# Turning a normed tile by 32x32 blocks and DRAM in place of TensorE, and score products side by side on four PSUM banks

## The chip, the core and the metric

The kernel runs on one core of one Trainium2 chip. The core has five engines that run side by side and meet by semaphores: PE (TensorE, matrix products), ACT (ScalarE), DVE (VectorE), POOL (GpSimd) and SP, which here only issues DMAs. The metric is device time in microseconds (us) of one execution.

## What is computed

64 independent graphs of 256 nodes with 256 features go through four graph-attention layers. Each layer ends in a residual and a layernorm. In short, per graph:

```python
x = norm(x + relu(softmax(mask(leaky(x W1 (x W2)^T))) @ (x W3)))        # layer 0
x = norm(x + elu(softmax(mask(leaky(s1 + s2^T))) @ (x W)))              # layer 1
h = relu(x mlp1 + b1); h = elu(gat(h, no mask, W_fc, a_fc)) + h         # layer 2
h = relu(h mlp2 + b2); h = elu(gat(h, adj, W_hand, a_hand)) + h
x = norm(x + relu(h))
x = norm(x + (4 heads of masked attention of x) @ wo^T + bo)            # layer 3
```

"gat" is an attention whose score is leaky(f1 + f2^T) of two columns of the projected input. All is float32.

## The kernel before

A matrix product of two float32 operands is made of three products of the faster fp32r kind: each operand is held as a high part and a low part, and high*low, low*high and high*high are summed (`product3`, L304). So each activation that feeds a product is first copied as its high part, by ACT, and then its low part is the whole less the high part, by DVE or by POOL. A product of a 256x256 activation with 256 columns of weights is twelve matmuls of 128x256.

The work on one graph is cut into named steps per engine (PE has 29: `g0`, `h0`, `s0`, `a0` of layer 0, `x0`, `h1`, `f1`, `a1` of layer 1, and so on). The table `ORDERS` gives for each engine the order of its steps in a round, and for each step its stage: in round k, step `name:s` works on graph k - s. With stages 0 to 9, about ten graphs are in flight, each at another place. An engine runs its steps strictly in the order of the table, round after round (`run`, L35), and a step begins with waits on semaphores that other engines' steps count up. So one late step holds all that stands behind it on its engine. There are 73 rounds; the first ones lack the late stages (the opening), the last ones the early stages (the closing).

PSUM has 8 banks. `enter(b, ...)` makes a PE step wait until the former tenant of bank b has been read out.

Three things that the change touches:

- **Turning a tile.** The normed output of a layer (xn, nodes on partitions) must be turned (features on partitions) before the next layer's products. Before the change this is done by PE for all of layers 1, 2 and 3: four transpositions of 128x128 into a PSUM bank (`transposes`, L314; steps `x0`, `x1`, `x3`), then ACT copies the high part (L560) and DVE takes the low part out of PSUM (L808). The attention matrices are turned in another way: DVE turns each 32x32 block (`turn`, L878), SP writes the tile to DRAM and reads it back in four pieces so that the blocks come to their places (L252, L261), ACT copies the high part and POOL takes the low part (L1159).
- **Scores of layer 3.** Steps `s40` and `s42` make the scores of heads 0 and 1 and of heads 2 and 3, both into banks 7 and 6 (L510), so `s42` stands after `w2` and `v2`, when DVE has read the first scores (L1109). These matmuls use 64 rows of the array.
- **Spare products.** `keep_busy` (L551) issues matmuls whose result nobody reads, ahead of certain steps of the opening and the closing: 335 of them, 95 by `SPARE_OPENING`, 52 by `SPARE_FILLING` and 188 by `SPARE_CLOSING`.

Steps that the prediction names, with their lines: on DVE `x40`, `x42` turn two heads' attention each (L1124), `p40` to `p43` take reciprocals (L1118), `i2`, `n2`, `j2` are layer 2's elu and residual (L1015, L1011, L1020), `ag0` ends layer 0's statistics (L889); on POOL `d40` to `d43` and `p40` to `p43` normalise one head each (L1227, L1234), `v0` and `n0` make layer 0's rstd and normed tile (L1163 to L1171), `m3` is a low part (L1159); on PE `h3`, `m2`, `k4` are products of twelve matmuls and `f3` is two small transpositions (L320); on ACT `u3`, `k4`, `p3`, `t1`, `t0`, `n2`, `o2`, `x0`, `p40`, `p41` are copies, biases and exponentials.

## Time and profile before

| | us |
|---|---|
| median of 3 runs | 2618.84 (2617.55 to 2623.7) |
| the profiled execution | 2616.98 |
| its span, first to last instruction | 2615.2 |
| PE busy | 2525.4 (97% of the span), 21399 matmuls |
| DVE busy | 2251.1 (86%) |
| ACT busy | 1968.4 (75%) |
| POOL busy | 1913.2 (73%) |
| DMA engines | 41.5% of their time in the hardware queue, 325.54 MB |
| mean granted TensorE clock | 0.988 |

The shares are averages over the opening, the steady rounds and the closing. Matmuls overlap one another, so what a group of them costs is read from the start of its first to the start of the next group's first, not from their durations. The same holds, by some 0.08 us an instruction, for DVE and ACT.

### The profile page before, as it was taken

The page shows a single profiled execution, that of the slowest core. Times are in us where ns is not written, and L with a number is a line of the kernel's source. Part 1 is how long each engine was busy: PE and PEld are TensorE (multiplying, and loading weights), DVE is VectorE, ACT ScalarE, POOL GpSimd, SP SyncE. Part 2 cuts the span into 40 slices and gives each one's busy share as a digit, 9 for nine tenths or more (in the row PEclk, how much of TensorE's full clock was granted, in tenths as well). Part 3 has the DMA queues.
Part 4 walks back from the last instruction along what each step waited for, and adds up shares of the span by engine and source line. Part 5 has one row for each costly group of instructions (what it writes and reads, how often), then busy time and mean ns, then how long its engine had stood idle before and what let it go on. Part 6 is the DMA issues. An engine that isn't in the chain of part 4 may idle for free. (4 is left out here: it accounts for less than half of the span.)

```text
span 2615.2 us, 64667 instructions
## 1 busy us (share of the span) xinstructions
PE 2525.4 (97%) x21399; PEld 2411.0 (92%) x21399; DVE 2251.1 (86%) x6252; ACT 1968.4 (75%) x4737; POOL 1913.2 (73%) x2439
## 2 busy tenths in 40 slices
PE   6899999999999999999999999999999999999886
PEld 5789999999999999999999999999999999999874
DVE  2478999899999998999999999999989999998874
ACT  2468877887887788778778877877887788787652
POOL 2457877877787877778787777878777787877543
PEclk8899999999999999999999999999999999999998
DMA  4214444444444444444444444344444444443333
GB/s 141 67 52 128 129 142 130 126 139 130 136 123 145 127 126 142 129 138 121 145 126 130 139 134 133 124 142 128 131 134 136 132 128 141 128 132 110 105 106 89
DMA packets 317115, 329.67 MB, mean 126 GB/s; under 512 B 35313, under 2 KB 248689, under 8 KB 316785
## 3 DMA queue, kind: packets, MB, share of 16 engines
q1 hardware_dynamic: 316784, 325.54, 41.5%
q8 instruction: 174, 2.85, 0.5%
q14 instruction: 157, 1.28, 0.2%
HBM read 174.41 MB, written 150.99 MB: 124 GB/s over the span
## 5 line engine op out<-in xcount | busy, mean ns | idle before, releaser
L1234 POOL TENSOR_TENSOR p<-p,rd 128x512 f32<-128x512 f32 x256 | 343.1, 1350 | 5.5
L1159 POOL TENSOR_TENSOR proT_lo<-sco,proT_hi 128x512 fp32r<-128x512 f32 x128 | 165.8, 1295 | 159.7 <-ACT proT_hi L560 159.7
L1171 POOL TENSOR_SCALAR xn<-act,nmean,rstd 128x256 f32<-128x256 f32 x384 | 237.1, 627 | 47.7 <-DVE act L1075 35.3
L786 ACT ACTIVATE p<-p,nmx 128x256 f32<-128x256 f32 x512 | 253.0, 496 | 10.9 <-DVE nmx L1109 10.9
L573 ACT ACTIVATE sco<-sco,nmax 128x256 f32<-128x256 f32 x384 | 192.6, 502 | 40.9 <-DVE nmax L872 36.1
L1181 POOL TENSOR_TENSOR act<-act,x 128x512 f32<-128x512 f32 x64 | 82.9, 1295 | 167.8 <-ACT act L623 167.8
L1109 DVE CUSTOM_DVE_ANT_0 p<-ps,mask 128x256 f32<-128x256 f32 x512 | 188.3, 414 | 15.4 <-PE ps L510 14.0
L872 DVE CUSTOM_DVE_ANT_0 sco<-ps,mask 128x256 f32<-128x256 f32 x384 | 144.9, 414 | 53.2 <-ACT ps L563 41.2
L808 DVE TENSOR_TENSOR xnT_lo<-ps,xnT_hi 128x512 fp32r<-128x512 f32 x192 | 129.7, 675 | 61.0 <-ACT xnT_hi L560 61.0
L1166 POOL TENSOR_TENSOR rstd<-vare,mhalf 128x2 f32<-128x2 f32 x256 | 178.1, 696 | 0.0
L1124 DVE STREAM_TRANSPOSE p<-p 128x1024 f32<-128x1024 f32 x128 | 158.6, 1239 | 18.0 <-POOL p L1234 17.7
L721 ACT ACTIVATE o3T<-ps,b2m 128x256 f32<-128x256 f32 x128 | 53.8, 471 | 152.5 <-PE ps L304 152.5
L1159 POOL TENSOR_TENSOR o1Tp_lo<-o1T,o1Tp_hi 128x1024 fp32r<-128x1024 f32 x64 | 153.7, 2402 | 13.3 <-ACT o1Tp_hi L560 11.1
L304 PE MATMUL ps<-h_lo,proT_hi 128*128 128x256 f32 x512 | 152.2, 297 | 11.0 <-POOL proT_lo L1159 6.8
L304 PE MATMUL ps<-xnT_lo,w_mlp_hi 128*128 128x256 f32 x512 | 150.6, 294 | 5.4 <-DVE w_fc_lo L820 2.6
L422 PE MATMUL ps<-w_fc_lo,o1Tp_hi 128*128 128x258 f32 x512 | 150.7, 294 | 3.2 <-DVE hfc_lo L975 2.7
L304 PE MATMUL ps<-o2T_lo,w_mlp_hi 128*128 128x256 f32 x512 | 145.5, 284 | 6.4 <-DVE act L949 6.4
L304 PE MATMUL ps<-pfcp_lo,hfc_hi 128*128 128x256 f32 x512 | 149.6, 292 | 0.0
L1159 POOL TENSOR_TENSOR pfcp_lo<-pfcp,pfcp_hi 128x512 fp32r<-128x512 f32 x64 | 83.1, 1298 | 87.2 <-ACT pfcp_hi L560 87.2
L423 PE MATMUL ps<-w_fc_hi,o1Tp_hi 128*128 128x256 f32 x512 | 145.6, 284 | 0.0
L422 PE MATMUL ps<-w_fc_hi,o1Tp_lo 128*128 128x258 f32 x512 | 145.4, 284 | 0.0
L304 PE MATMUL ps<-h_hi,proT_lo 128*128 128x256 f32 x512 | 145.0, 283 | 0.0
(240 smaller groups left out, 12396.6 us busy)
## 6 DMA issues: line engine op xcount, KB each, us to landing
scratch<-p SPq DMA_DIRECT2D x128, 512.0 KB, 3.0
p4T<-scratch SPq DMA_DIRECT2D x512, 128.0 KB, 3.5
scratch_pro<-act SPq DMA_DIRECT2D x192, 256.0 KB, 2.3
sco<-scratch_pro SPq DMA_DIRECT2D x768, 64.0 KB, 1.9
x0Tp<-in_xT SPq DMA_DIRECT2D x64, 256.0 KB, 2.6
x<-in_x SPq DMA_DIRECT2D x64, 256.0 KB, 2.8
scratch_o<-sco SPq DMA_DIRECT2D x64, 256.0 KB, 2.1
o3r<-scratch_o SPq DMA_DIRECT2D x256, 64.0 KB, 2.5
```

The costliest lines, as they stand in the source:

```text
L304: ins = nc.tensor.matmul(dst(m), lhs[a][:, k, (off + m) * P:(off + m + 1) * P], rhs[b][:, k, :], start=(k == 0 and i == 0), stop=(k == kt ...
L422: nc.tensor.matmul(ps[:, 4, 0:C2], lhs, WP["fc"][b][:, k, 0:C2], start=(k == 0 and i == 0), stop=(k == HT - 1 and i == 2))
L423: ins = nc.tensor.matmul(ps[:, 5, 0:C], lhs, WP["fc"][b][:, k, C2:], start=(k == 0 and i == 0), stop=(k == HT - 1 and i == 2))
L573: ins = nc.scalar.activation(sco[i][:, :, m, :], sco[i][:, :, m, :], ACT.Exp, scale=-1.0, bias=nmax[i][:, m:m + 1], accum_out=den[i][:, m: ...
L786: ins = nc.scalar.activation(rows_, rows_, ACT.Exp, scale=-1.0, bias=nmx4[:, h, m:m + 1], accum_out=den4[:, h, m:m + 1])
L872: ins = V.tensor_tensor_reduce(sco[i][:, :, m, :], whole(m), by_tiles(mask16[:, m, :]), -1.0, BIG, ALU.add, ALU.min, nmax[i][:, m:m + 1])
L1109: ins = V.tensor_tensor_reduce(p4v[h // 2][:, h % 2, m, :, :, :].rearrange("p w b j -> p w (b j)"), bank[7 - h % 2][:, m, :].rearrange("p ...
L1124: V.transpose(p4[c][:, :, :], p4[c][:, :, :]).then_inc(S["p4x"], 1)
L1159: return G.tensor_tensor(lo, whole, hi.bitcast(fp32), ALU.subtract)
L1166: G.tensor_tensor(rstd[i][:, :], vare[i][:, :], mhalf[:, :], ALU.pow).then_inc(s_rs, 1)
L1171: ins = G.tensor_scalar(xn[:, m, :], y[:, m, :], nmean[i][:, m:m + 1], rstd[i][:, m:m + 1], ALU.add, ALU.mult)
L1234: G.tensor_tensor(rows_, rows_, rd4[:, h, :].unsqueeze(2).unsqueeze(3).broadcast_to([P, NT, QUADS, CT * QP]), ALU.mult).then_inc(S["p4n"], 1)
```

## The change

The title names two edits; the code has more. Layer 1's normed tile is no longer turned by PE: PE's step `x1` is gone. DVE's `x1` now turns the 32x32 blocks of xn1 into `act[1]`; SP's new steps `u1` and `j1` write it to a new DRAM buffer and read it back in four pieces into a new tile `xr`; ACT's `x1` copies the high part from `xr`; POOL's new step `w1` takes the low part, which DVE did. So that the blocks fit, xn1 is stored by column halves, and DVE's `z3`, which reads it, is two instructions in place of one. The four heads' scores go to banks 7, 6, 0 and 1, so `s40` and `s42` can stand in a row. Layer 0's `g0`, `h0`, `s0` wait for bank 0 by `enter`. The small tiles `dent` and `rdb` share `lrow`. The spare products are all gone. The tables of all five engines are new.

```diff
 ORDERS = {
...
-    "pe": "x0:2 d2:5 v4:7 n2:4 s40:7 w2:5 v2:5 s42:7 a1:3 h1:2 c2:4 g0:0 a0:1 a3:6 f1:2 r2:4 h0:0 m3:5 s0:0 x1:3 f2:4 a4:7 x3:6 m2:3 y4:7 h3:5 q4:6 k4:6 f3:5",
+    "pe": "a0:2 a3:7 f1:3 r2:5 h0:1 m3:6 a4:8 s0:1 x3:7 f2:5 y4:8 q4:7 h3:6 m2:4 k4:7 f3:6 x0:2 v4:7 n2:4 d2:5 s40:7 s42:7 v2:5 w2:5 a1:3 h1:2 c2:4 g0:0",
...
 }
-SPARE_OPENING = "h0:0:4 s0:0:3 g0:1:17 a0:0:7 h0:1:4 s0:1:4 x0:0:4 h1:0:15 h0:2:3 s0:2:3 x0:1:4 h0:3:3 s0:3:3 m2:0:16 a1:1:5"
-SPARE_FILLING = "r2:0:5 s0:4:3 m2:1:2 d2:0:11 m2:2:2 f3:0:29"
-SPARE_CLOSING = "m3:-5:2 x1:-3:2 a3:-5:2 m3:-4:2 x1:-2:2 a3:-4:11 x1:-1:2 r2:-1:6 m3:-2:7 s40:-3:3 a3:-2:17 m3:-1:17 s40:-2:3 s42:-2:5 a3:-1:19 a4:-2:25 s40:-1:1 s42:-1:5 a4:-1:52 y4:-1:5"
...
+    SCORE_BANKS = (7, 6, 0, 1)
...
-        xn1 = [sb(f"xn1_{i}", [P, NT, C]) for i in range(3)]
+        xn1 = [sb(f"xn1_{i}", [P, CT, NT, P]) for i in range(3)]
...
-        dent = sb("dent", [P, N // QP, QP])
+        dent = lrow[:, :].rearrange("p (c j) -> p c j", j=QP)
+        rdb = lrow
         rdc = sb("rdc", [P, N // QP])
-        rdb = sb("rdb", [P, N])
+        xr = sb("xr", [P, CT, NT, P])
...
+            def xn_out(t):
+                sp.wait_ge(S["xn1_x"], t + 1)
+                wait(sp, S["xn1_dma"], back(t - 1))
+                sp.dma_start(scratch_xn.rearrange("p w n -> p (w n)"), flat(act[1])).then_inc(S["xn1_dma"], 16)
+
+            def xn_in(t):
+                sp.wait_ge(S["xn1_dma"], sent(t))
+                wait(sp, S["xnT1"], t)
+                rows_ = xr[:, :, :, :].rearrange("p b a n -> p (b a n)").rearrange("p (q n) -> p q n", q=QUADS)
+                for w in range(QUADS):
+                    sp.dma_start(rows_[w * QP:(w + 1) * QP, :, :], scratch_xn[:, w, :].rearrange("(q j) n -> j q n", q=QUADS)).then_inc(S["xn1_dma"], 16)
...
-            def x1_(t):
-                pe.wait_ge(S["xn1"], t + 1)
-                enter(3, "xnT1", t + 1)
-                transposes(bank[3], xn1[t % 3]).then_inc(S["xnT1_mm"], 1)
...
-                            ins = nc.tensor.matmul(bank[7 - g % 2][:, m, :], qT[a][rows_, g // 2, m * P:(m + 1) * P], by_quads(kT[b][rows_, g // 2, :]),
+                            ins = nc.tensor.matmul(bank[SCORE_BANKS[g]][:, m, :], qT[a][rows_, g // 2, m * P:(m + 1) * P], by_quads(kT[b][rows_, g // 2, :]),
...
-            def keep_busy(name, t):
-
-                b, count = spare.get((name, t), (0, 0))
-                for _ in range(count):
-                    nc.tensor.matmul(ps[:, b, 0:N], WP["W3"][0][:, 0, 0:P], WP["W3"][0][:, 1, :], start=True, stop=True)
...
             def x1_(t):
-                ac.wait_ge(S["xnT1_mm"], t + 1)
+                ac.wait_ge(S["xn1_dma"], back(t))
                 renew("o1_mm", 2 * t + 2)
-                copy(xnT[1][0][:, :, :], bank[3]).then_inc(S["xnT1h"], 1)
+                high_of_turned(xnT[1], xr).then_inc(S["xnT1h"], 1)
...
             def t1(t):
                 dv.wait_ge(S["pro1"], t + 1)
-                wait(dv, S["xn1"], t)
-                turn(1).then_inc(S["pro1_x"], 1)
+                wait(dv, S["xn1_dma"], sent(t - 1))
+                turn(1, sco[1]).then_inc(S["pro1_x"], 1)
...
             def x1_(t):
-                dv.wait_ge(S["xnT1h"], t + 1)
-                low_part(xnT[1], bank[3]).then_inc(S["xnT1"], 1)
+                dv.wait_ge(S["xn1"], t + 1)
+                turn(1, xn1[t % 3]).then_inc(S["xn1_x"], 1)
...
             def z3(t):
                 dv.wait_ge(S["r3"], t + 1)
-                V.scalar_tensor_tensor(act[2][:, :, :], act[2][:, :, :], 0.0, xn1[t % 3][:, :, :], ALU.max, ALU.add).then_inc(S["y2"], 1)
+                for m in range(NT):
+                    row = tiles_of(act[2])[:, m]
+                    ins = V.scalar_tensor_tensor(row, row, 0.0, xn1[t % 3][:, :, m, :], ALU.max, ALU.add)
+                ins.then_inc(S["y2"], 1)
...
+            def w1(t):
+                po.wait_ge(S["xnT1h"], t + 1)
+                low_of_turned(xnT[1], xr).then_inc(S["xnT1"], 1)
```

**PE, where layer 1's tile was turned.** In a steady round before, PE has these rows between `s0` and `m2`: `x1` (xn_2 is one of the three xn1 tiles), `f2`, `a4`, `x3`:

```order
L304 MATMUL ps<-x0Tp_hi,gT_hi 128x256
L314 MATMUL ps<-ident,xn_2 128x128 x4
L320 MATMUL ps<-ident,cols 128x128 x4
L536 MATMUL ps<-p4T,v 64x256 x8
L314 MATMUL ps<-ident,xn_1 128x128 x4
L304 MATMUL ps<-xnT_lo,w_mlp_hi 128x256
```

After the change PE has at this place `x3` and `f2`, then `y4`:

```order
L309 MATMUL ps<-x0Tp_hi,gT_hi 128x256
L319 MATMUL ps<-ident,xn_1 128x128 x4
L325 MATMUL ps<-ident,cols 128x128 x4
L309 MATMUL ps<-w_woT_lo,o4T_hi 128x256
```

`x1` has left, and `a4` (L536, now L538) has moved ahead of `s0`. Further on, `h3` is followed by `m2`, `k4` and `f3`, where it was followed by `q4`, `k4` and `f3`.

**POOL, where the four heads are normalised.** Before, the rows of one round from `o2`'s low part on (p4_0 holds heads 0 and 1, p4_1 heads 2 and 3):

```order
L1159 TENSOR_TENSOR o1Tp_lo<-o1T1,o1Tp_hi 128x1024
L1227 TENSOR_TENSOR rd4<-some3,den4 128x2
L1159 TENSOR_TENSOR gT_lo<-sco0,gT_hi 128x512
L1234 TENSOR_TENSOR p4_0<-p4_0,rd4 128x2x4x64
L1227 TENSOR_TENSOR rd4<-some3,den4 128x2
L1234 TENSOR_TENSOR p4_0<-p4_0,rd4 128x2x4x64
L1159 TENSOR_TENSOR proT3_lo<-sco2,proT3_hi 128x512
L1227 TENSOR_TENSOR rd4<-some3,den4 128x2 x2
L1234 TENSOR_TENSOR p4_1<-p4_1,rd4 128x2x4x64 x2
```

After:

```order
L1157 TENSOR_TENSOR gT_lo<-sco0,gT_hi 128x512
L1157 TENSOR_TENSOR o1Tp_lo<-o1T0,o1Tp_hi 128x1024
L1225 TENSOR_TENSOR rd4<-some3,den4 128x2 x2
L1232 TENSOR_TENSOR p4_0<-p4_0,rd4 128x2x4x64 x2
L1225 TENSOR_TENSOR rd4<-some3,den4 128x2
L1232 TENSOR_TENSOR p4_1<-p4_1,rd4 128x2x4x64
L1225 TENSOR_TENSOR rd4<-some3,den4 128x2
L1232 TENSOR_TENSOR p4_1<-p4_1,rd4 128x2x4x64
L1157 TENSOR_TENSOR proT3_lo<-sco2,proT3_hi 128x512
```

Head 0's product (`p40`) now stands behind head 1's denominator (`d41`), where it stood ahead of it.

**DVE, from the turn of heads 0 and 1 on.** Before, behind it come one reciprocal, layer 1's clamp, another reciprocal and the elu of layer 1:

```order
L1124 STREAM_TRANSPOSE p4_0<-p4_0 128x1024
L1118 RECIPROCAL den4<-den4 128x2
L954 TENSOR_SCALAR act1<-act1 128x512
L1046 RECIPROCAL rden2<-den2 128x2
L949 SCALAR_TENSOR_TENSOR act1<-ps,rden1,act1 128x256 x2
```

After:

```order
L1122 STREAM_TRANSPOSE p4_0<-p4_0 128x1024
L1006 TENSOR_SCALAR ex2<-ex2 128x1024
L1116 RECIPROCAL den4<-den4 128x2
L949 TENSOR_SCALAR act1<-act1 128x512
L1010 SCALAR_TENSOR_TENSOR att<-att,o1T0 128x1024
L944 SCALAR_TENSOR_TENSOR act1<-ps,rden1,act1 128x256 x2
L923 COPY cols1<-ps 128x4
L803 TENSOR_TENSOR h1_lo<-ps,h1_hi 128x512
```

`n2` (ex2), `i2` (att) and `h1` stood ahead of this turn and now stand behind it. Between it and `ag0` there also come, new in this stretch, `e1` (two masks), `x1` (the new turn), `o3` and `a4`.

## Rows read from the trace of the kernel before

**Rows 1.** Busy time by stretch; columns: stretch, length, PE, PEld, DVE, ACT, POOL, PEclk, DMA, GB/s.

```profile
0.00:178.00 178.00, 137.74 (x943) 131.25 (x944) 85.69 (x209) 72.65 (x160) 66.17 (x79) 0.88 0.29 93
214.00:2344.70 2130.70, 2130.47 (x18370) 2044.04 (x18370) 1938.81 (x5433) 1717.62 (x4146) 1678.47 (x2127) 1.00 0.44 133
2344.70:2616.00 271.30, 222.22 (x1796) 202.02 (x1794) 195.97 (x523) 148.83 (x361) 143.28 (x206) 0.96 0.35 105
```

**Rows 2.** PE timeline (start us, us, instruction), step g0 of graphs 7 and 63.

```profile
214.07 0.28 PE L304 MATMUL ps<-x0Tp_lo,A_hi 128*128 128x256 f32 x1
...
2344.72 0.28 PE L304 MATMUL ps<-x0Tp_lo,A_hi 128*128 128x256 f32 x1
```

**Rows 3.** PE timeline, step x1 and the next step's start.

```profile
2281.71 0.60 PE L314 MATMUL ps<-ident,xn 128*128 128x128 f32 x4
2282.14 0.60 PE L320 MATMUL ps<-ident,cols 128*128 128x128 f32 x4
```

**Rows 4.** PE timeline, from the last matmul of n2 into s40.

```profile
2295.80 0.28 PE L304 MATMUL ps<-xnT_hi,w_mlp_hi 128*128 128x256 f32 x1
2296.01 0.39 PE L510 MATMUL ps<-kT_lo,qT_hi 64*128 64x256 f32 x2
2296.23 0.28 PE L510 MATMUL ps<-kT_hi,qT_lo 64*128 64x256 f32 x2
```

**Rows 5.** Groups of DVE by line and shape: count, busy us, mean ns, idle before.

```profile
L872 DVE CUSTOM_DVE_ANT_0 sco<-ps,mask 128x256 f32<-128x256 f32 x384 | 144.9, 414 | 53.2 <-ACT ps L563 41.2 <-DMA scratch_o<-sco 11.9
L878 DVE STREAM_TRANSPOSE act<-sco 128x512 f32<-128x512 f32 x192 | 132.2, 689 | 7.4 <-ACT sco L573 7.4
L808 DVE TENSOR_TENSOR xnT_lo<-ps,xnT_hi 128x512 fp32r<-128x512 f32 x192 | 129.7, 675 | 61.0 <-ACT xnT_hi L560 61.0
```

**Rows 6.** Page, part 5: POOL's low parts of turned tiles.

```profile
L1159 POOL TENSOR_TENSOR proT_lo<-sco,proT_hi 128x512 fp32r<-128x512 f32 x128 | 165.8, 1295 | 159.7 <-ACT proT_hi L560 159.7
```

**Rows 7.** Page, part 6: DMA issues, count, KB each, us to landing.

```profile
scratch_pro<-act SPq DMA_DIRECT2D x192, 256.0 KB, 2.3
sco<-scratch_pro SPq DMA_DIRECT2D x768, 64.0 KB, 1.9
```

**Rows 8.** DVE timeline of one steady round, i2, n2, x40, g0, ag0.

```profile
1122.84 1.22 DVE L1015 SCALAR_TENSOR_TENSOR att<-att,o1T 128x1024 f32<-128x1024 f32 x1
1123.98 0.69 DVE L1011 TENSOR_SCALAR ex<-ex 128x1024 f32<-128x1024 f32 x1
...
1125.60 1.25 DVE L1124 STREAM_TRANSPOSE p<-p 128x1024 f32<-128x1024 f32 x1 [0.20 <-POOL p L1234]
...
1130.39 0.69 DVE L808 TENSOR_TENSOR gT_lo<-ps,gT_hi 128x512 fp32r<-128x512 f32 x1 [0.34 <-ACT gT_hi L560]
...
1139.98 0.25 DVE L889 BATCH_NORM_AGGREGATE mv<-stat 128x2 f32<-128x6 f32 x2
```

**Rows 9.** POOL timeline of that round: p40, d42 and d43, p42 and p43, v3, v0.

```profile
1121.88 1.04 POOL L1234 TENSOR_TENSOR p<-p,rd 128x512 f32<-128x512 f32 x1
...
1126.78 0.53 POOL L1227 TENSOR_TENSOR rd<-some,den 128x2 f32<-128x2 f32 x2
1127.27 3.02 POOL L1234 TENSOR_TENSOR p<-p,rd 128x512 f32<-128x512 f32 x2
...
1139.39 0.19 POOL L1163 TENSOR_TENSOR vare<-mv,eps 128x2 f32<-128x2 f32 x1 [0.47 <-DVE mv L889]
...
1141.63 0.20 POOL L1163 TENSOR_TENSOR vare<-mv,eps 128x2 f32<-128x2 f32 x1
```

**Rows 10.** ACT timeline of that round: u3, n2, end of p41.

```profile
1112.47 0.81 ACT L563 ACTIVATE ps<-ps,cols 128x256 f32<-128x256 f32 x2 [0.22 <-PE ps L320]
...
1116.12 0.84 ACT L668 ACTIVATE o1T<-ps,w_b 128x256 f32<-128x256 f32 x2 [0.33 <-PE ps L304]
...
1120.83 0.19 ACT L786 ACTIVATION_READ_ACCUMULATOR p<-p,nmx 128x1 f32 x1
```

**Rows 11.** PE timeline, spare products in the opening.

```profile
19.51 0.84 PE L551 MATMUL ps<-w_W_hi 128*128 128x256 f32 x3
```

More of the change, by code:

```diff
@@ L8, with run @@
 ORDERS = {
[5 rows of a table removed]
[L14 to L28 removed]
[5 rows of a table added]
+}
 def parse(text):
     return [(name, int(stage)) for name, stage in (x.split(":") for x in text.split())]
[L35 removed]
+def run(engine, steps, B, before={}):
     order = parse(ORDERS[engine])
@@ L689, in f2 @@
                 wait(ac, S["d2_mm"], t)
+                wait(ac, S["att"], t)
                 leaky(lrow[:, :], ps[:, 4, 0:N], fmax[:, 0:1]).then_inc(S["lrow"], 1)
```

79 lines of the change are left out of this document (38 added, 41 removed), and 8 rows, old and new, of the table ORDERS.

## The prediction, as it was made

> **What bounds the kernel now.** I read the busy times by stretch first [rows 1]: between 214.0 and 2344.7 us PE is busy for 2130.47 of 2130.70 us, at full granted clock; DVE has 1938.81, ACT 1717.62, POOL 1678.47. The reader is to see that PE has no gap there, so that a round lasts as long as PE's instructions in it. Then the starts of `g0` of graphs 7 and 63 [rows 2]: (2344.72 − 214.07) / 56 = 38.05 us a round. By the same 56, DVE has 34.6 us of work a round, ACT 30.7, POOL 30.0; and a matmul takes 2130.47 / 18370 = 0.116 us of PE from start to start, twelve of them 1.39 us. The opening (214 us) and the closing (2616 − 2344.7 = 271 us) are not full: PE is busy for 137.74 of the first 178 us at clock 0.88, and for 222.22 of the last 271.30 at 0.96. Last come the timelines of DVE, POOL and ACT in one round [rows 8 to 10], for what stands between a wait and its release.
>
> **What PE gives back.** `x1` goes: its four transpositions start at 2281.71 and the next step at 2282.14 [rows 3], 0.43 us a round. The score steps in a row: a change from 128x256 products to the 64-row ones of `s40` costs 2296.01 − 2295.80 = 0.21 us where the normal pitch is 0.12 [rows 1, 4], an extra 0.1, and the two-fold group inside stands at 0.22 for two. With `s40` and `s42` in a row one entry and one exit of the four go. I take 0.2 us for each, 0.4 together; bounds 0 (the extra follows the tile, not the shape) and 0.4. So PE's sum falls from 38.05 to 37.2 us. Were nothing else in the way, that is 56 × 0.85 = 47 us. The steady stretch has no spare products to lose; those stood in the ends.
>
> **What the others get, in one round.** DVE: the low part of `x1` cost 675 ns, a turn costs 689 [rows 5], so ±0; `z3` as two instructions is one fixed part more, some 0.08 as the overlap of neighbours (1.22 against a pitch of 1.14, [rows 8]); total 34.7. ACT: one copy for another, 30.7; it now waits at `x1` for the read-back, with `f2`, `q4` and `w2` queued behind. POOL: `w1` is a low part like those of 1295 ns [rows 6], 31.3; queued behind it are `k4`, `w2`, `l0`. DVE's `x1` waits for POOL's `n1` one stage before, ahead of `h0`, `ag3`, `r2`. DMA: 256 KB out in 2.3 us and four pieces of 64 KB in, 1.9 us [rows 7], beside a mean share of 0.44, which has room; SP's `j1` waits 2.3 us for `u1` to land, and holds `o1`, `lt`, `st`, `lx`, whose users stand rounds away by their stages. By these sums every engine stays below 37.2, and the forecast would be faster. What speaks against it is order.
>
> **A ring of waits.** I followed the new tables from step to step: who must wait for whom between one round and the same step in the next. The heaviest closed chain is this: DVE's turn of heads 0 and 1 (`x40`), then DVE in its own order to `ag0`; POOL `v0`, `n0`, `m3`; PE `h3`, `m2`, `k4`, `f3`; ACT from `u3` to `p41`; DVE's reciprocal; POOL `d41`, `p40`, `p41`; DVE `x40` of the next round. Nothing on it waits for PE's total, so the round can't be shorter than its sum:
> - DVE: from `x40` at 1125.60 to the end of `ag0` at 1139.98 + 0.25 = 1140.23 is 14.63, less the 0.34 wait in it, 14.29 [rows 8]. Behind `x40` the new table adds: `n2` 0.61 (0.69 less 0.08 overlap), `i2` 1.14, `h1` 0.6 (the low part, 0.69 in rows 8), `e1` two masks of 414 less 80 ns, 0.67 [rows 5], three more of 0.6 (`x1`'s turn, `o3`'s turn, `a4`, the first two of 689 ns), `z3`'s 0.08. That is 4.9: DVE 19.2.
> - POOL: `v0` and `n0`, sized by one such pair, 1141.63 − 1139.39 = 2.24 [rows 9]; `m3` 1.30 [rows 6]: 3.5.
> - PE: 36 products of 0.116, 4.2, and `f3` up to its first bank 0.4: 4.6.
> - ACT: from 1112.47 to 1120.83 + 0.19 = 1121.02, 8.55, less the 0.33 wait [rows 10]: 8.2.
> - DVE's reciprocal 0.15; POOL `d41` 0.25 (half of 0.53) and two products at 1.04, 2.3 [rows 9]; hand-offs, six of some 0.05 (an estimate): 0.3.
> Sum 19.2 + 3.5 + 4.6 + 8.2 + 0.15 + 2.3 + 0.3 = 38.25. What fixed parts still overlap at the seams takes it to 37.8. Upward: the two products of rows 9 take 3.02 us, not 2.08, when DVE runs beside them: 39.2. In the new order `p40` waits behind `d41` and then `p40` and `p41` stand in a row with `x40` behind them, so that all of it counts. I take 38.2: DVE stands waiting for just these products, so that little runs beside them. PE, 37.2 of work in 38.2, then waits about 1 us a round, ahead of `h3` for `m3`'s low part. Steady stretch: 56 × (38.2 − 38.05) = +8 us. The gain of 47 has gone into that wait.
>
> The products' price is what rows 9 show as 1.04 or 1.51 us. The Trainium skill, "SBUF — State Buffer", section "Who interferes with whom", says that a DVE instruction with two SBUF inputs, or in a two-port mode, shuts out a GpSimd instruction that reads SBUF for its whole length. By that rule the products run at their short time while DVE waits, which is the low end, and at the long one if its score steps or a masked sum still stand beside them, the 39.2.
>
> The turn itself: by rows 3 and 5 PE's way costs 0.43 us of the bound engine, and DVE pays the same by either. The Trainium skill, "VectorE: DVE Perf Modes", section "Rules for kernel authors", advises TensorE for a full 128x128 transposition where PSUM will do, since VectorE turns only blocks of 32x32. By that rule the change should lose; by rows 3 it wins 24 us of the 47. No row decides it, since the rule does not weigh which engine is full.
>
> **The two ends.** A graph's way gets longer: before, x1 was 0.43 + a copy of some 0.6 + 0.68, say 1.7 us; now 0.69 + 2.3 + 1.9 + 0.6 + 1.3 = 6.8 us [rows 5 to 7]. In the ends, where a graph's own latency counts, up to +5 in each; in a pipeline part of it hides: +5 together, bounds 0 and +10. The spare products go, about 335 in the three tables; they stood in gaps, so their own 335 × 0.12 = 40 us is worth at most 10 to the path. But they kept PE's clock: at the lower level (2.4 to 1.2 GHz) a product takes 0.21 us (0.84 for three with the last one's tail, [rows 11]) against 0.116, +0.095 each. The ends have about 943 + 1796 − 335 = 2400 real products [rows 1]; if all ran at the lower level, +228 us, of which much falls in gaps. The mean clock of the ends is already 0.88 and 0.96 with spares. I take one in fifteen more of them on the path, +15; bounds −10 and +40.
>
> **The sum.** The profiled execution took 2616.98 us (its span 2615.2 and 1.8 around it); 2617.0 + 8 + 5 + 15 = 2645. The median of the three is 1.9 us above that execution, so 2645 to 2647; I say 2646. Its own range, from 37.95 to 38.45 us a round and the ends' bounds narrowed: 2628 to 2664.
>
> **The rivals.**
> - *PE stays the bound at 37.2 us.* The ring would have to be a microsecond shorter than I add it up: overlap at every seam, and the DVE stretch shorter because instructions in my 14.29 us moved out of it too. For it: every engine's busy sum is below 37.2 and PE filled its rounds completely before. Against: the terms are measured ones. Time: 2617 − 47 + 5 + 15 + 2 = 2592.
> - *The ring at 37.85.* 56 × −0.2 = −11, ends +18: 2626, no change that can be told.
> - *The ring at 39, products held at 1.5 us.* The place is POOL's `p40` and `p41`, the price 0.47 us each; it decides once DVE's two-input work falls beside them. 56 × 0.9 = +50, ends +18: 2687. For it: the 3.02 of rows 9. Against: DVE should be standing at `x40`.
> - *The detour comes too late,* so that the copy at ACT's `x1`, and with it `w1` and PE's `m2`, hold the round. SP has 15 issue steps in a row, and if `j1` lags, `m2` waits. The time is like my forecast with the wait at another place, 38.0 to 38.6: 2650. A form in which the change doesn't do what it says: PE's saving is hidden where the extra at `s40` follows the 64-row tile and not the change of shape: then PE stands at 37.6 and 2592 + 22 = 2614.
>
> **How the numbers follow.** 0.48 for the forecast, 0.18 for PE at 37.2 (0.02 of it at 37.6), 0.16 for the ring at 37.85, 0.13 for 39, 0.05 for the late detour. Three runs of before lie within 0.23%, so about 0.3%, 8 us, is what can be told from no change. Faster: 0.18 and a part of the 37.85 case, 0.2. Same (2611 to 2627): 0.16. Slower: 0.64. The range leaves out most of the first case's fast half and the worst of the 39 case: 2596 to 2682.
>
> **What would show it.** Right: `g0` to `g0` about 38.2; PE's share of the steady stretch 97%, with its gap ahead of `h3`, released by POOL's proT low part; DVE's gap ahead of the turn of p4_0, released by POOL's product; the products near 1.04 us; a lower clock in the first 178 and the last 270 us; both ends longer by 5 to 15. Wrong: a PE without gaps and 37.2 a round; a gap ahead of `m2` released by `w1`; an interval of `s40` to the step behind `s42` without the 0.4 less; the ends' clock unchanged without the spares. The forecast stands or falls with whether the ring's 38.2 is above or below PE's 37.2; an error of 1 us in 38 turns its sign.

## The result, and the profile after

The changed kernel takes 2687.47 us (median of four runs, 2677.14 to 2690.14), the one before 2618.2 on the same chip: 1.0256 times, with the interval 1.0229 to 1.0284. The profiled execution took 2690.14, its span is 2688.3 us. The page of the profile, parts 1 and 2:

```profile
PE 2509.2 (93%) x20808; PEld 2377.0 (88%) x20808; DVE 2250.1 (84%) x6316; ACT 1951.2 (73%) x4737; POOL 1967.9 (73%) x2503
PEclk8889999999999999999999999999999999999986
```

The busy times by stretch (columns as in [rows 1]), which answer to [rows 1], and PE's timeline at `g0` of graphs 7 and 63, which answers to [rows 2]:

```profile
0.00:178.00 178.00, 112.61 (x690) 106.01 (x690) 79.20 (x194) 65.07 (x144) 62.21 (x78) 0.84 0.30 97
230.00:2413.00 2183.00, 2144.51 (x18147) 2040.36 (x18146) 1940.71 (x5492) 1700.42 (x4145) 1722.22 (x2183) 1.00 0.48 143
2413.00:2688.00 275.00, 204.28 (x1592) 184.26 (x1590) 191.85 (x527) 147.24 (x360) 150.90 (x207) 0.89 0.37 108
```

```profile
230.04 0.28 PE L309 MATMUL ps<-x0Tp_lo,A_hi 128*128 128x256 f32 x1
...
2412.96 0.28 PE L309 MATMUL ps<-x0Tp_lo,A_hi 128*128 128x256 f32 x1
```

A round lasts (2412.96 − 230.04) / 56 = 38.98 us where it lasted 38.05: +52 us. The opening is 16 us longer, the closing 5: +21. Together that is the span's +73. PE is idle for 38.5 us of the steady stretch, where it had no gap; DVE, ACT and POOL did about as much work a round as before. So no engine's sum of work sets the round; something makes the engines wait for one another.

Is it the forecast's ring? The timelines of POOL and PE at `m3` and `h3`:

```profile
1179.88 1.31 POOL L1157 TENSOR_TENSOR o3Tp_lo<-o3T,o3Tp_hi 128x512 fp32r<-128x512 f32 x1
```

```profile
1180.99 0.28 PE L309 MATMUL ps<-xnT_hi,w_wqT_hi 128*128 128x256 f32 x1
1181.24 0.39 PE L309 MATMUL ps<-w_hand_lo,o3Tp_hi 128*128 128x258 f32 x1
```

The low part ends at 1181.19 and `h3` starts 0.05 us later; in all 36 rounds from 600 to 1980 us it starts 0.05 to 0.08 us after that end, where before there was 0.9 us between. The other hand-overs of the ring are as tight in these rounds (medians): `v0` starts 0.08 us after `ag0`'s end, `u3` 0.04 after the matmuls that it reads, `m2` 0.08 after `o2`, `x40` 0.03 after POOL's product. In the kernel before, `v0` came 1.4 us after `ag0`. The ring is there. The rest of it in that round, on ACT, POOL and DVE (they answer to [rows 8 to 10]):

```profile
1186.03 0.81 ACT L557 ACTIVATE ps<-ps,cols 128x256 f32<-128x256 f32 x2
1187.41 0.63 ACT L554 ACTIVATE proT_hi<-sco 128x512 fp32r<-128x512 f32 x1 [0.57 <-DMA sco<-scratch_pro]
...
1188.74 0.63 ACT L554 ACTIVATE gT_hi<-sco 128x512 fp32r<-128x512 f32 x1
...
1191.11 1.06 ACT L554 ACTIVATE o1Tp_hi<-o1T 128x1024 fp32r<-128x1024 f32 x1
```

```profile
1192.24 2.41 POOL L1157 TENSOR_TENSOR o1Tp_lo<-o1T,o1Tp_hi 128x1024 fp32r<-128x1024 f32 x1 [0.83 <-ACT o1Tp_hi L554]
1194.60 0.49 POOL L1225 TENSOR_TENSOR rd<-some,den 128x2 f32<-128x2 f32 x2
1195.04 2.04 POOL L1232 TENSOR_TENSOR p<-p,rd 128x512 f32<-128x512 f32 x2
```

```profile
1158.49 1.25 DVE L1122 STREAM_TRANSPOSE p<-p 128x1024 f32<-128x1024 f32 x1
...
1177.31 0.23 DVE L884 BATCH_NORM_AGGREGATE mv<-stat 128x2 f32<-128x6 f32 x2
...
1197.12 1.25 DVE L1122 STREAM_TRANSPOSE p<-p 128x1024 f32<-128x1024 f32 x1
```

So: DVE from `x40` to `ag0`, POOL to `m3`'s end (22.7 us), PE to what `u3` reads, ACT from `u3` by `t1` and `t0` to `o2`, POOL `m2`, `d40`, `d41`, `p40`, `p41`, and `x40` again. Two things stand in it that the forecast hadn't: ACT waits there for a DMA, and the way from ACT back to `x40` leads over POOL's `m2`, not over ACT's `p41`. In this round the wait is `t1`'s, 0.57 us for layer 1's read-back. Over the 36 rounds `t1` waits in 8, 2.9 us in all; far more comes from `t0`, which waits for layer 0's read-back in 22 rounds, up to 1.8 us. It delays what stands behind it on ACT: `o2`, the ring's next link, and `n2`, which frees the bank that PE's `s42` needs (waits of ACT, then of PE; us in total, times, longest):

```profile
ACT gT_hi L554 <- DMA sco<-scratch_pro: 14.7, 22, 1.8
```

```profile
PE ps L512 <- ACT o1T L662: 9.6, 13, 1.5
PE ps L309 <- POOL xnT_lo L1157: 4.5, 8, 0.9
PE ps L538 <- DMA p4T<-scratch: 3.3, 8, 0.8
```

Why the read-back is late shows the chain of waits in the next round, and with it ACT's timeline: layer 0's write to DRAM takes 4.1 us to land, and `t0` waits 0.42 us behind the read-back.

```profile
1220.33 4.10 DMA scratch_pro<-act
...
1225.75 2.06 DMA sco<-scratch_pro
```

```profile
1227.83 0.63 ACT L554 ACTIVATE gT_hi<-sco 128x512 fp32r<-128x512 f32 x1 [0.42 <-DMA sco<-scratch_pro]
```

The page's part 6 (DMA issues, KB each, us to landing), after; [rows 7] have 2.3 for the first of these:

```profile
scratch_pro<-act SPq DMA_DIRECT2D x192, 256.0 KB, 3.0
...
x<-in_x SPq DMA_DIRECT2D x64, 256.0 KB, 4.0
scratch_o<-sco SPq DMA_DIRECT2D x64, 256.0 KB, 4.1
```

The same page before:

```profile
x<-in_x SPq DMA_DIRECT2D x64, 256.0 KB, 2.8
scratch_o<-sco SPq DMA_DIRECT2D x64, 256.0 KB, 2.1
```

SP's timeline (start, us of issue), after, suggests a reason, which e16 and e18 test below: six transfers of 256 KB are issued within 3 us, and layer 0's write (1181.20) is the last of them. Before, the same six lie over 10 us:

```profile
1178.34 0.34 SPq L245 DMA_DIRECT2D scratch_pro<-act  x1
1178.73 0.42 SPq L228 DMA_DIRECT2D x0Tp<-in_xT  x1
1179.19 0.91 SPq L238 DMA_DIRECT2D out<-xn  x1
1180.15 0.47 SPq L234 DMA_DIRECT2D x<-in_x  x1
1180.72 0.37 SPq L272 DMA_DIRECT2D scratch_o<-sco  x1
1181.20 0.40 SPq L245 DMA_DIRECT2D scratch_pro<-act  x1
1181.64 5.56 SPq L254 DMA_DIRECT2D sco<-scratch_pro  x8
```

```profile
1101.90 0.35 SPq L235 DMA_DIRECT2D x0Tp<-in_xT  x1
1105.73 0.40 SPq L245 DMA_DIRECT2D out<-xn  x1
1106.23 1.38 SPq L252 DMA_DIRECT2D scratch_pro<-act  x1
...
1111.15 0.38 SPq L267 DMA_DIRECT2D scratch_o<-sco  x1
1111.63 0.38 SPq L252 DMA_DIRECT2D scratch_pro<-act  x1
1112.05 0.45 SPq L241 DMA_DIRECT2D x<-in_x  x1
```

Layer 0's write, taken by itself, lands in 4.1 us (median of the 36 rounds) where it took 2.07.

### The profile page after: what moved, and what is told of

Read it like the earlier page. It is cut to its first block, busy times and chain, and to the rows that moved or that the text cites. A ratio compares the mean times of both kernels' runs of the same rounds, so it can differ in the third digit from the quotient of the medians.

```text
span 2688.3 us, 64123 instructions
## 1 busy us (share of the span) xinstructions
PE 2509.2 (93%) x20808; PEld 2377.0 (88%) x20808; DVE 2250.1 (84%) x6316; ACT 1951.2 (73%) x4737; POOL 1967.9 (73%) x2503
## 4 chain that ended last, share of the span: by engine, by line
PE 28%; DVE 17%; DMA 16%; POOL 12%; ACT 10%; issue 6%; SPq 5%; ACTq 0%; DVEq 0%; POOLq 0%
PE ps L309 19%; DMA scratch_pro<-act 6%; POOL p L1232 6%; DMA sco<-scratch_pro 3%; ACT p L781 3%; DVE p L1122 3%; POOL act L1190 2%; ACT sco L567 2%; PE ps L425 2%; PE ps L424 2%; PE ps L538 2%; DMA scratch_xn<-act 2%; DVE stat L878 2%; SPq L254 2%; DMA p4T<-scratch 2%
## 5 line engine op out<-in xcount | busy, mean ns | idle before, releaser
L1232 POOL TENSOR_TENSOR p<-p,rd 128x512 f32<-128x512 f32 x256 | 316.8, 1248 | 10.0
L1169 POOL TENSOR_SCALAR xn<-act,nmean,rstd 128x256 f32<-128x256 f32 x384 | 212.9, 565 | 133.0 <-DVE act L1072 109.8
L1161 POOL TENSOR_TENSOR vare<-mv,eps 128x2 f32<-128x2 f32 x256 | 55.6, 217 | 296.4 <-DVE mv L884 296.4
L1107 DVE CUSTOM_DVE_ANT_0 p<-ps,mask 128x256 f32<-128x256 f32 x512 | 182.9, 412 | 2.7 <-PE ps L512 2.6
L873 DVE STREAM_TRANSPOSE act<-sco 128x512 f32<-128x512 f32 x192 | 132.9, 692 | 36.7 <-ACT sco L567 35.2
L538 PE MATMUL ps<-p4T,v 128*64 128x256 f32 x1024 | 132.3, 396 | 22.8 <-DMA p4T<-scratch 22.6
L554 ACT ACTIVATE gT_hi<-ps 128x512 fp32r<-128x512 f32 x64 | 38.4, 600 | 153.8 <-PE ps L309 153.8
L1190 POOL TENSOR_TENSOR act<-act,xn 128x512 f32<-128x512 f32 x64 | 140.4, 2193 | 10.5 <-DVE act L944 10.5
L309 PE MATMUL ps<-h_hi,proT_hi 128*128 128x256 f32 x512 | 146.6, 286 | 0.0
```

The source lines that it names most:

```text
L309: ins = nc.tensor.matmul(dst(m), lhs[a][:, k, (off + m) * P:(off + m + 1) * P], rhs[b][:, k, :], start=(k == 0 and i == 0), stop=(k == kt ...
L538: ins = nc.tensor.matmul(bank[6][g * HD:(g + 1) * HD, c, :], v4[:, k, h * HD:(h + 1) * HD], p4Tv[:, c, g, k, :, :, :], start=(k == 0), sto ...
L1107: ins = V.tensor_tensor_reduce(p4v[h // 2][:, h % 2, m, :, :, :].rearrange("p w b j -> p w (b j)"), bank[SCORE_BANKS[h]][:, m, :].rearrang ...
L1169: ins = G.tensor_scalar(xn[:, m], y[:, m], nmean[i][:, m:m + 1], rstd[i][:, m:m + 1], ALU.add, ALU.mult)
L1190: G.tensor_tensor(act[1][:, :, :], act[1][:, :, :], xn0[t % 2][:, :, :], ALU.add).then_inc(S["y1"], 1)
L1232: G.tensor_tensor(rows_, rows_, rd4[:, h, :].unsqueeze(2).unsqueeze(3).broadcast_to([P, NT, QUADS, CT * QP]), ALU.mult).then_inc(S["p4n"], 1)
```

## The experiments

Times are medians; each ratio is to the kernel before on the same chip. "Round" is (`g0` of graph 63 − `g0` of graph 7) / 56. Unless said otherwise an edit is made in the kernel after the change, and a diff shows its main lines only, cut short with "...". Kernels without a trip leave out that part of the computation: the readers wait for DVE's turn instead and read what lies in the tile.

### The suspects of the forecast

**e1_no_trip.** Layer 1's trip left out; ACT's copy and POOL's low part read xn1 as it is.

```diff
-"sp": "i42:8 u1:4 j1:4 o1:3 ..."
+"sp": "i42:8 o1:3 ..."
-                ac.wait_ge(S["xn1_dma"], back(t))
+                ac.wait_ge(S["xn1_x"], t + 1)
-                high_of_turned(xnT[1], xr)
+                high_of_turned(xnT[1], xn1[t % 3])
```

> The changed kernel without the DRAM round trip of layer 1's tile: DVE turns the blocks as before into act1, but ScalarE and GpSimd read the tile xn1 itself in its place (the four pieces are not moved across partitions, so the values are another matrix), and SyncE's steps u1 and j1 are gone. Every engine's order and count of instructions is otherwise that of the changed kernel. The changed kernel took 2687 us and 39.0 us a round. Theory of the trips (the 39.0 is made of DRAM transfers in SyncE's queue, the new ones and those that are late behind them): the round falls to 38.2 or below, 2630 to 2645 us in all. Theory of the ring of computing engines (DVE, GpSimd, PE, ScalarE, no transfer in it; 38.2 as I added it up, 39.0 if its terms were sized too low): 39.0 stays, 2680 to 2687 us.

Measured: 2666.47, 1.0178 [1.0162, 1.0195]; round 38.72, opening 223.6.

**e2_trip_unread.** The trip stays, but ACT's `x1` neither waits for it nor reads what it brings, and POOL's `w1` doesn't read it either.

```diff
-                ac.wait_ge(S["xn1_dma"], back(t))
-                high_of_turned(xnT[1], xr)
+                high_of_turned(xnT[1], xn1[t % 3])
```

> The changed kernel with the whole round trip (u1 and j1 in SyncE's queue, all five transfers), but nobody waits for its landing except SyncE's own queue: ScalarE and GpSimd read xn1 itself as soon as DVE's turn is done (another matrix as input). It parts the trip into its two costs. If the cost is the way of the tile through DRAM (step m2 late on PE), this kernel is as fast as the one without the trip. If it is what stands behind u1 and j1 in SyncE's queue and the load of the transfers, it stays near 2687 us and 39.0 us a round. The ring theory expects 2680 to 2687 too.

Measured: 2678.86, 1.0228 [1.0213, 1.0243]; round 38.88.

Both times lie between the two that each text had stated. The trip costs 21 us of 69. Nine go when nobody waits for it, twelve more when its five DMAs are gone; the nine alone are hardly clear of noise, since the interval of e2 and that of the change overlap. The trip is no more than a third of the loss.

**e3_p40_first.** Head 0's product ahead of head 1's denominator.

```diff
-"po": "... d40:7 d41:7 p40:7 p41:7 ..."
+"po": "... d40:7 p40:7 d41:7 p41:7 ..."
```

> The changed kernel with GpSimd's product of head 0 (p40) ahead of head 1's denominator (d41), as the kernel before has it; nothing else. Ring theory: one product of 1.0 us leaves the chain of waits, the round falls by 0.5 to 1.0 us, 2635 to 2660 us. Trips theory: within 0.2 us a round, 2680 to 2695 us.

Measured: 2686.67, 1.0259 [1.0244, 1.0275]; round 39.03. No change: POOL comes to `d40` late, from `m2`, so `d41` is no longer waited for, and the sum of the four is the same in any order. With this the forecast's last link, ACT's `p41` and DVE's reciprocal, falls: by the ring as it was added up, the swap gives back 0.5 to 1.0 us a round.

**e4_spares** gives the spare products back to the kernel after (opening and filling as before, the closing's last six entries); **e5_before_nospares** takes them from the kernel before.

```diff
+SPARE_CLOSING = "a3:-1:19 a4:-2:25 s40:-1:1 s42:-1:5 a4:-1:52 y4:-1:5"         (e4)
-SPARE_OPENING = "h0:0:4 s0:0:3 ..."                                            (e5)
+SPARE_OPENING = SPARE_FILLING = SPARE_CLOSING = ""
```

> The changed kernel with the spare products back in the opening and filling (as in the kernel before, bank 4 and 6) and with 107 of those of the closing (bank 5; the earlier ones of the closing would meet a bank in use). Steady rounds unchanged at 39.0. Theory that the clock of the ends was lost with the spares: the ends (505 us together, against 484.5 in the kernel before) get 8 to 20 us shorter, 2668 to 2680 us, with a granted clock of the first 178 us nearer 0.88 than 0.84. Theory that the ends are longer by the longer way of a graph alone: no gain, 2687 us or some us more.

> The kernel before without its spare products, nothing else. Theory of the forecast (the spares kept PE's clock in the ends): 10 to 20 us slower, 2628 to 2638, with the granted clock of the first 178 us near 0.84 and of the closing near 0.89, as in the changed kernel. By the run with spares in the changed kernel (6 us) rather 2622 to 2630. If the spares do nothing: 2616 to 2620.

Measured: e4 2680.8, 1.0241 [1.022, 1.0262], granted clock 0.86 in the first 178 us and 0.91 in the last 275 us. e5 2622.02, 1.0021 [1.001, 1.0032], clock 0.86 and 0.87 (0.88 and 0.96 with spares, [rows 1]). In the kernel before, the spares are worth 5.5 us, not 15. In the kernel after, e4's median is 7 us lower, but the intervals overlap.

**e6_row.** The kernel before with only `s40` and `s42` in a row, on four banks; DVE's `s42`, `s43` move too.

```diff
-"pe": "... n2:4 s40:7 w2:5 v2:5 s42:7 ..."
+"pe": "... n2:4 s40:7 s42:7 w2:5 v2:5 ..."
-"dv": "v2:5 p41:7 s42:7 s43:7 i2:5 ... s40:6 rb2:4 s41:6 x0:1 p40:6 i1:2"
+"dv": "v2:5 p41:7 i2:5 ... s40:6 rb2:4 s41:6 s42:6 x0:1 p40:6 s43:6 i1:2"
```

> The kernel before with the score steps in a row alone: s42 right behind s40, the heads in banks 7, 6, 0 and 1, layer 0's steps waiting for bank 0 by enter, DVE's s42 and s43 moved to where p40 stands; of the spare products of the closing 107 stay (bank 5). Layer 1's tile is turned by PE as before. PE's sum falls by 0.4 us a round by the forecast's price (22 us in all, 2596 us). But bank 1 is filled by n2 just ahead, so s42 may wait for ScalarE to read it: then 38.0 to 38.1 a round and 2612 to 2625 us, the saving hidden.

Measured: 2702.57, 1.0331 [1.031, 1.0352]; round 39.45. Slower than the whole change. DVE's groups here (count, busy us, mean ns, idle before):

```profile
L1018 DVE SCALAR_TENSOR_TENSOR att<-att,o1T 128x1024 f32<-128x1024 f32 x64 | 114.0, 1781 | 67.7 <-ACT ex L708 67.7
L1014 DVE TENSOR_SCALAR ex<-ex 128x1024 f32<-128x1024 f32 x64 | 108.9, 1701 | 0.0
```

In the kernel before these two take 1.25 and 0.75 us in the mean. With `s42` and `s43` gone from ahead of them they take 0.5 and 0.95 us more: in all 35 rounds from 600 to 1980 us the first stands beside a product of POOL's (0.7 us of overlap) and the second beside the low part of POOL's `t3` (1.2 us). Neither time that was expected came. So this run doesn't show the row's saving: the new order has its own price.

### Places in the ring

**e7_i40_first.** SP reads heads 0 and 1 back before heads 2 and 3 go out. **e8_no_heads_trip.** The four heads' trips left out; `a4` waits for the turn alone.

```diff
-"sp": "... o40:7 i5:6 o42:7 i40:7"                                             (e7)
+"sp": "... o40:7 i5:6 i40:7 o42:7"
-                    pe.wait_ge(p4_dma[c], back(t))                             (e8)
+                    pe.wait_ge(S["p4x"], 2 * t + c + 1)
```

> The changed kernel with one swap in SyncE's table: i40 (read-back of heads 0 and 1, four pieces) ahead of o42 (write of heads 2 and 3), where it stood behind it. By the first four runs the ring of computing engines is out (a product less in it moved nothing) and the new trip of layer 1's tile is 21 of the 69 us. Theory now: the round is a ring that runs through the old DRAM trips too (heads' trip, PE a4, layer 0's scores and their trip, ScalarE, heads again); i40's four issues then stand between the landing of o42 and i42. The swap takes their 1.8 us out of the ring, part of which another chain gives back: 38.4 to 38.6 us a round instead of 39.0, 2655 to 2670 us. If no DRAM trip of the heads is in the ring: 39.0 and 2680 to 2690; if i40 ahead only makes o42 later by its issues, slower than 2690.

> The changed kernel without the heads' DRAM round trip (o40, i40, o42, i42 gone; PE's a4 multiplies by what lies in its tile since the start, as soon as DVE's turn is done, so the heads' outputs are left out of the computation in effect). It takes half of the bytes off the DMA queues and eight issues off SyncE. Theory of the ring through the heads' trip: the round falls to 37.5 to 38.3 us, 2600 to 2645 us. If the ring runs through other things, 38.7 to 39.0 stays, 2670 to 2687.

Measured: e7 2677.94, 1.0233 [1.0212, 1.0255], round 38.79. e8 2664.93 (2660.67 to 2680.98), 1.021 [1.0173, 1.0247], round 38.72. e7 is not clear of no change: its interval overlaps that of the change. In e8 the median is 22 us lower, with a spread of 20. The heads' trips are 2 of the 4.5 MB that all trips of a graph move, and without them the round gives back only 0.26 of its 0.93 us, less than its text had forecast for a ring through these trips: bytes alone aren't it.

**e10_i2_early.** DVE's `i2` ahead of `p43`, so that no POOL product stands beside it.

```diff
-"dv": "... x40:6 n2:4 p43:6 b1:2 i2:4"
+"dv": "... x40:6 n2:4 i2:4 p43:6 b1:2"
```

> The changed kernel with DVE's i2 (att<-att,o1T, two inputs in SBUF, 1.22 us) moved from behind b1 to right behind n2; the last steps of DVE's round are x40, n2, i2, p43, b1. In the changed kernel GpSimd's last product (p43) takes 1.90 us where three others take 1.00 to 1.04, always while i2 runs, and its y1 takes 2.27 us where the kernel before has 1.29, always while j2 (att<-ex,att) runs; behind both on GpSimd stands what DVE's st1 waits for. Theory of the locks (a DVE instruction with two SBUF inputs and a GpSimd instruction stand in for one another, and the orders of the tables decide whom it hits): with i2 earlier p43 is back at 1.04 us, the round falls by 0.4 to 0.9 us, to 38.1 to 38.6, 2640 to 2665 us. Theory that only DRAM trips hold the round: no change, 2680 to 2690.

Measured: 2695.16, 1.028 [1.0263, 1.0298]; round 39.16. POOL's products, by group:

```profile
L1232 POOL TENSOR_TENSOR p<-p,rd 128x512 f32<-128x512 f32 x256 | 264.1, 1042 | 10.0
```

After the change this mean is 1248 ns. All products are now short, and the round isn't shorter: the 0.86 us that `p43` loses beside `i2` are off the ring, while `i2`'s new place adds 0.25 to DVE's stretch. The forecast gain of 0.4 to 0.9 us a round didn't come.

**e11_orders.** Other tables for SP, ACT, DVE and POOL, made for a shorter ring, with SP's issues further apart and the spares back.

```diff
-"sp": "i42:8 u1:4 j1:4 o1:3 lt:0 st:9 lx:1 o5:6 o0:1 i1:3 i0:1 ... i5:6 o42:7 i40:7"
+"sp": "o42:8 i42:8 u1:4 j1:4 st:9 o5:6 o1:3 o0:1 lt:0 i1:3 i0:1 ... i5:6 lx:1 i40:7"
```

> The changed kernel's steps with four new tables (SyncE, ScalarE, DVE, GpSimd; PE's as it is) and the spare products of the kernel with spares. The tables were chosen so that GpSimd's product p43, its t3 and y1 meet fewer two-input DVE instructions, i40 is read back later than i42, and x is loaded late in the round. Nothing of the computation differs. Theory that the locks and the trips are all that holds the round above PE's sum (37.5 us by the shortest time of each group in the changed kernel's trace): 37.6 to 38.0 a round, 2600 to 2625 us, as fast as the kernel before or faster. If the saving of the new steps is given back elsewhere: above 2640.

Measured: 2649.1, 1.0102 [1.0084, 1.0121]; round 38.01, opening 234.5, closing 284.8. Layer 0's write lands in 1.98 us here. The steady loss is gone; the ends took 14 us more than after the change, 35 more than before. Many orders differ, so this run alone names no cause.

### The read-backs that ACT waits for

Four kernels: layer 0's trip gone (e12); all trips gone but those of `o1`, `o3`, `o5` (e13); DVE's two instructions that hold POOL up (`i2`, `j2`, two SBUF inputs; the "locks") made turns of one input, so that a sum is left out, with all trips (e14) and with those of e13 (e15).

```diff
-"sp": "i42:8 u1:4 j1:4 o1:3 lt:0 st:9 lx:1 o5:6 o0:1 i1:3 i0:1 o3:6 ..."
+"sp": "i42:8 u1:4 j1:4 o1:3 lt:0 st:9 lx:1 o5:6 i1:3 o3:6 ..."                       (e12)
+"sp": "o1:3 lt:0 st:9 lx:1 o5:6 i1:3 o3:6 i3:6 i5:6"                           (e13, e15)
+                V.transpose(att[:, :, :], o1T[t % 2][:, :, :]) ...             (e14, e15: i2)
+                V.transpose(att[:, :, :], ex2[:, :, :]) ...                    (e14, e15: j2)
```

> The changed kernel without layer 0's DRAM round trip alone (o0, i0). In the changed kernel o0's write lands 4.1 us after its issue (2.1 in the kernel before, where SyncE does not issue five others just ahead), and ScalarE's t0, behind which the copy of n2 stands that frees bank 1 for PE's s42, waits for its read-back 22 times in 36 rounds. If this is the trip that counts: 38.3 to 38.6 us a round, 2650 to 2668 us, more than the 21 us of the run without layer 1's trip. If not: 2680 to 2690.

> The changed kernel without three of its six DRAM round trips: layer 1's tile (u1, j1), layer 0's weights (o0, i0) and the heads' (o40, i40, o42, i42). The readers wait for DVE's turn in their place and read what lies there, so these three tiles are not moved across partitions. Orders of the computing engines as in the changed kernel. Trips theory (the round is a ring through DRAM trips, whose landing times vary and are lengthened where SyncE issues seven transfers in 3.5 us): 37.5 to 38.1 us a round, 2590 to 2630 us. Locks theory (DVE's two-input instructions and GpSimd's stop one another on the ring): 38.6 to 39.0 stays, 2655 to 2680 us.

> The changed kernel with DVE's i2 (att<-att,o1T) and j2 (att<-ex,att) each replaced by a block transposition of the same tile (one SBUF input, 1.25 us where they took 1.22): the residual sum of the wide layer is left out of the computation. All trips and orders stay. GpSimd's p43 should be back at 1.04 us and its y1 at 1.29. Locks theory: 38.0 to 38.3 us a round, 2630 to 2650 us. Trips theory: 38.9 to 39.0 stays, 2680 to 2690 us.

> Both edits together: three trips less, and i2 and j2 as transpositions. Each theory alone expects here the time that its own edit gives alone; if both take turns, so that either holds the round when the other is gone, only this one reaches PE's sum of 37.4 to 37.6 us a round: 2585 to 2610 us. If it stays above 38.2 (the forecast's ring of computing engines, 38.2), there is a third cause in the order of the computing engines: 2630 us or more.

| | median us | ratio [95%] | round | opening, closing |
|---|---|---|---|---|
| e12 | 2634.7 | 1.0055 [1.0035, 1.0075] | 38.18 | 217.5, 276.7 |
| e13 | 2614.21 | 0.9978 [0.9968, 0.9987] | 37.96 | 217.0, 267.3 |
| e14 | 2673.4 | 1.019 [1.017, 1.021] | 38.87 | 227.6, 268.3 |
| e15 | 2608.23 | 0.9945 [0.9928, 0.9962] | 37.95 | 220.4, 266.5 |

e12 is the finding: one trip less, and one that the change didn't add, and 53 of the 69 us are gone. ACT in e12 goes through `t1` and `t0` without idle time:

```profile
1195.84 0.63 ACT L554 ACTIVATE proT_hi<-sco 128x512 fp32r<-128x512 f32 x1
...
1197.08 0.64 ACT L554 ACTIVATE gT_hi<-sco 128x512 fp32r<-128x512 f32 x1
```

Of these 53, 45 are the steady rounds' (56 × 0.80) and most of the rest the opening's. The locks are worth 14 us with the trips, 6 without. But the round takes little of it: 38.87 for 38.98 in e14 (6 us), and 37.95 for 37.96 in e15. And e15, with both suspects gone, still stands at 37.95 and not at 37.2, with the ring's hand-overs as tight as above (`h3` 0.05 us after `m3`'s end in the median): that is the ring's own length.

### What makes the landing late

**e16_small.** `lx`, `st` and `o5` move a sixteenth of their columns from graph 1 on, everything issued as before. **e17_t0_late.** ACT's `t0` behind `k4`, `p3`, `n2`, `o2`, so that the read-back has more time; POOL's `t0` moves behind `m2`. **e18_spread.** SP's table alone: `st` ahead of `u1`, `lx` behind `i3`.

```diff
+                n = C if t == 0 else 16                                        (e16)
+                sp.dma_start(x0[:, :, 0:n], x[t][:, :, 0:n]).then_inc(S["x0_in"], 16)
-"ac": "... t1:3 k4:7 t0:1 p3:6 n2:4 o2:4 x0:2 ..."                             (e17)
+"ac": "... t1:3 k4:7 p3:6 n2:4 o2:4 t0:1 x0:2 ..."
-"po": "... t1:3 t0:1 m2:4 d40:7 ..."
+"po": "... t1:3 m2:4 t0:1 d40:7 ..."
-"sp": "i42:8 u1:4 j1:4 o1:3 lt:0 st:9 lx:1 o5:6 o0:1 i1:3 i0:1 o3:6 i3:6 o40:7 ..."   (e18)
+"sp": "i42:8 st:9 u1:4 j1:4 o1:3 lt:0 o5:6 o0:1 i1:3 i0:1 o3:6 i3:6 lx:1 o40:7 ..."
```

> The changed kernel with three transfers made small: x's load, the store of the output and the write of o3 move a sixteenth of their bytes from the second graph on (the rest of the output and of the input is left out). All issues, waits and orders stay. These three are issued within 2.5 us just ahead of o0. Theory of the burst (layer 0's trip counts because its write lands at 4.1 us among six neighbours, where 2.1 is its time alone): o0's landing falls to 2.2 to 2.8 us and the time by 20 to 40 us, 2648 to 2667. Theory that the trip counts by its place in the orders and not by its neighbours: 2675 to 2690.

> The changed kernel with ScalarE's t0 behind o2 (it stands ahead of p3 and n2), and GpSimd's t0 behind m2. So the copy of n2 that frees bank 1 for PE's s42 no longer stands behind the read-back of layer 0. If the ring is PE s0, layer 0's trip, ScalarE t0, n2, bank 1, PE s42, s0: it is cut here, and the time falls by 10 to 50 us, to 2640 to 2677. If PE's a0, which needs t0's tile some steps on, is then late in its turn: 2690 to 2720.

> The changed kernel with two entries of SyncE's table moved: st (store of the output) ahead of u1 and lx (load of x) behind i3. Nothing is left out of the computation. It takes two of the six 256 KB transfers out of the burst ahead of layer 0's write. Burst theory: o0 lands at 3 to 3.5 us in place of 4.1, 8 to 20 us less, 2667 to 2680. Otherwise 2683 to 2692.

Measured: e16 2641.69, 1.0089 [1.0069, 1.0109], round 38.31, and layer 0's write lands in 2.03 us. e18 2651.17, 1.0131 [1.0108, 1.0153], round 38.39, landing 3.27. Both are faster than their texts allowed. ACT's wait at `t0` over the same stretch, in e16 and in e18, where after the change it was 14.7 us in 22 rounds:

```profile
ACT gT_hi L556 <- DMA sco<-scratch_pro: 1.2, 3, 0.7
ACT gT_hi L554 <- DMA sco<-scratch_pro: 4.1, 4, 1.2
```

e17 2704.75, 1.0332 [1.0314, 1.035], round 39.23. There ACT's wait for layer 0's read-back is gone, but POOL now has `t0`'s low part between `m2` and the products, on the ring, for 1.1 us a round; the time fell into the range of its second case, for another reason than the one stated:

```profile
1206.16 1.29 POOL L1157 TENSOR_TENSOR gT_lo<-sco,gT_hi 128x512 fp32r<-128x512 f32 x1
```

So the lateness follows the number of bytes issued just ahead of the write (e16) and their place in SP's order (e18, which moves every byte), and ACT's wait and the round follow the lateness. PE shows the same where `s42` begins: the mean time between the starts of its matmuls there is above the shortest of the 56 rounds by 0.52 us after the change, 0.14 in e18, 0.03 in e16 and 0.01 in e12. Not parted is what the late landing costs by `t0`'s wait and what by SP itself, which stands waiting for it ahead of its next issues. None of the versions that do all of the work beats the kernel before.

## Where the prediction was right and where it failed

The ring's pieces, each a mean over the 35 to 37 rounds that begin between 600 and 1980 us, taken between the instructions named (starts, where no end is named; us; the pieces add to the round):

| | `x40` start to `m3` end | to `h3` | `h3` to `u3` | `u3` to `o2` end | `o2` end to `x40` | round |
|---|---|---|---|---|---|---|
| before | 19.39 | 0.89 | 4.59 | 5.62 | 7.57 | 38.06 |
| after | 22.79 | 0.06 | 5.01 | 5.95 | 4.96 | 38.77 |
| e12 | 22.77 | 0.06 | 4.98 | 5.41 | 4.96 | 38.18 |
| e13 | 22.72 | 0.06 | 4.82 | 5.40 | 4.95 | 37.96 |
| e15 | 22.70 | 0.06 | 4.82 | 5.44 | 4.96 | 37.97 |
| e16 | 22.82 | 0.06 | 4.99 | 5.45 | 4.96 | 38.28 |
| e18 | 22.78 | 0.06 | 5.00 | 5.54 | 4.95 | 38.34 |
| e17 | 22.71 | 0.06 | 4.98 | 5.38 | 6.07 | 39.21 |

- **That a ring of waits takes PE's place: right, and shown.** `h3` waits for `m3`'s low part in every round of every variant, and with the trips and locks gone the round is 37.96 (e13, e15), inside the forecast's 37.8 to 39.2, 0.3 below its 38.25. The turn of sign that the forecast named, ring above or below PE's sum, fell as it said. But the ring by itself is no longer than the round of before (38.05): it hides PE's gain, and doesn't make the kernel slower. That the kernel is slower, as forecast, comes in the rounds from what the forecast left out, and there the sign was luck.
- **DVE and POOL, 19.2 + 3.5 = 22.7:** measured 22.79. Right.
- **PE, 4.6:** 4.82 in e13, a little too small; 0.1 of it is at `h3` itself, whose second product starts 0.22 us after its first, where 0.12 is the pitch. The 5.01 after the change hold PE's wait at `m2` for layer 1's tile, 0.24 us a round against 0.01 in e13.
- **ACT to `x40`, 8.2 + 0.15 + 2.3 = 10.65:** 10.35 in e13 (5.40 + 4.95), nearly the same sum by another way. The link over `p41` was the wrong one; it leads over `o2` and POOL's `m2` (2.41 us). e3 shows it.
- **The step that failed: ACT's stretch was counted without its waits for DRAM,** a term put at nothing. The forecast summed 8.2 us from `u3` to `p41` in which ACT waits for no transfer, took the DMAs' mean share of 0.44 as room, and said only of `o1`, `lt`, `st` and `lx` behind `j1` that their "users stand rounds away by their stages". Layer 0's `o0` and `i0`, further back in the same queue, it didn't weigh: their user, ACT's `t0`, stands in the same round (`o0:1` and `i0:1` in SP's table, `t0:1` in ACT's), and its copy is on the ring. The landing times were taken from the page of before (2.3 and 1.9 us, [rows 7]); in SP's new order the write lands in 4.1. In the table the wait shows in ACT's own piece, 5.95 against 5.41 in e12; ACT is idle at `t0` for 0.41 us a round and at `t1` for 0.08. These 36 rounds are on the mean 0.2 shorter than the 56. Size: +1.0 us a round between e13 and after, of which e12 gives back 0.80; most of the rest lies between `h3` and `u3`, where PE waits at `m2` for layer 1's tile. That is the forecast's missing 44 us in the steady stretch (+52 against +8), to within the 0.3 that the ring was counted too long.
- **The late detour as a rival:** its mechanism, a read-back that holds ACT, is the nearest to what happened, but it named layer 1's trip. (SP's new table has 17 steps, where this rival counts 15.) That one costs 21 us by e1, and with it gone `t0` still waits (0.62 us a round); layer 0's, slowed by what SP now issues ahead of it, costs 53 by e12. The two can't be added: they share the DMA engines and the ring.
- **The rival with products at 1.5 us** gave 2687, the measured time, for a wrong reason: `p40` and `p41` took 1.02 each, as the forecast held. The one product that is held, `p43`, is off the ring (e10). In the kernel before it was one product too: the 3.02 us of [rows 9] are 1.04 and 2.02, where the forecast priced 1.51 for each.
- **PE's saving:** `s40` and `s42` with their exits take 0.39 less and `x1`'s 0.43 are gone, as predicted. Where each of PE's groups (one line, one set of tiles) is given the shortest time from its start to the next one's in the 56 rounds, the sum falls from 37.8 to 37.1 us: 0.7 of the 0.85. The ring hides it.
- **PE's share:** predicted 97%, measured 98.2% of the stretch at a round of 38.98. Ends of matmuls are modelled, and a busy time hides short waits; what the round costs is read from starts. The gap isn't ahead of `h3`, as forecast, either: by the same measure as in e16 and e18 PE loses 0.13 us a round there, 0.52 at `s42` and 0.24 at `m2`.
- **The ends, +20:** measured +21, and that the two agree is luck. The spares are 5.5 us by e5, where the forecast had 15 (e4's 7 are not clear of noise). Most of the rest goes with the trips: in e13 the opening and the closing take 484.3 us, without spares, where they took 505.4 after and 484.6 before. With layer 0's trip alone gone the opening is 217.5 for 230.0, so layer 1's longer way is not the whole of it; the ends were not taken apart further. That the clock would suffer was right, 0.88 to 0.84 and 0.96 to 0.89; its price was overrated, since e4 gives back 0.02 of each and at most some 7 us.

The lock that the forecast weighed is as the Trainium skill says in "SBUF — State Buffer", section "Who interferes with whom": a DVE instruction with two SBUF inputs and a POOL instruction that reads SBUF don't run together. The timelines of DVE and of POOL in after:

```profile
1160.69 1.21 DVE L1010 SCALAR_TENSOR_TENSOR att<-att,o1T 128x1024 f32<-128x1024 f32 x1
```

```profile
1160.90 1.90 POOL L1232 TENSOR_TENSOR p<-p,rd 128x512 f32<-128x512 f32 x1
```

POOL's product, 1.04 alone, ends 0.90 us after DVE's instruction, so the trace agrees. By that rule the change should lose where such pairs fall on the ring. They hardly do: without them the piece from `x40` to `m3`'s end is 22.71 for 22.79, and of e14's 14 us only 6 are in the steady rounds.

## What to carry to other kernels

Where every engine runs a fixed order round after round, the round is the longest closed chain of waits, and a chain must be summed with the DMAs in it, at the landing times of the new issue order and not of the old. So when a change rewrites the DMA queue's table, list what is issued within a few microseconds of each transfer that somebody waits for, even of transfers that the edit doesn't touch. An engine with idle time isn't free time for a round: ask which instruction in its order the ring passes through.

## What the runs showed of the hardware

- **Landing times grow with what is issued just before.** A 256 KB write from SBUF to DRAM landed in 2.07 us (median) where one other such transfer was issued in the 3 us ahead of it, in 4.1 us as the sixth of six within 3 us, in 3.27 with two of them moved away (e18), in 2.03 with three of them cut to a sixteenth (e16). The mean DMA share was 0.44 and 0.48: a mean far from full says nothing of a burst.
- **Landing times vary from round to round, and the rounds with them:** layer 0's write took up to 5.3 us, and the rounds were 37.9 to 40.1 us after, where before they were 37.8 to 38.7, with that write at up to 3.4 us and PE setting the pace.
- **An elementwise DVE instruction can be the one that is held:** in e6 the one-input `TENSOR_SCALAR` of 128x1024 took 1.70 us instead of 0.75 in the mean, beside POOL's low part of a turned tile (1.2 us of overlap in each of 35 rounds). In the kernel before it stood beside a POOL product for 0.47 us of each round and took 0.69.
